# Own keys stored inside the second attention, bias rows and tree rows loaded at other places, shared buffers in the last two stages

**Profiler page.** The page is one execution under the profiler, slowest core; times in us unless marked ns, Lnnn a source line. Parts: engine busy times, 40 slices in busy tenths (PEclk is TensorE's granted clock), DMA queues, the critical chain, the costliest instruction groups (busy, mean ns, idle before and its releaser), DMA issues. The chain is left out here.

```text
span 3377.9 us, 51485 instructions
## 1 busy us (share of the span) xinstructions
PE 2837.0 (84%) x17143; PEld 2274.4 (67%) x17143; DVE 2198.2 (65%) x5915; ACT 1728.2 (51%) x3702; POOL 1135.3 (34%) x743
## 2 busy tenths in 40 slices
PE   4888888588786959999999995497999999998377
PEld 2454455266655738999999994375888888887276
DVE  3666666353353458888888873416888888886765
ACT  1444444132132228778888862223777677764047
POOL 1576767210030012111111100003676666663052
PEclk6999999678876979999999997697999999999678
DMA  4434341002101341011011000134211111110075
GB/s 103 118 95 113 94 111 33 6 2 76 53 1 45 106 132 34 24 32 32 17 32 32 22 1 18 41 108 152 64 56 64 50 56 60 59 50 18 0 204 153
DMA packets 158550, 208.08 MB, mean 62 GB/s; under 512 B 24971, under 2 KB 126260, under 8 KB 157788
## 3 DMA queue, kind: packets, MB, share of 16 engines
q1 hardware_dynamic: 150108, 175.43, 18.7%
q0 software_dynamic: 8192, 29.48, 3.2%
HBM read 146.43 MB, written 16.06 MB: 48 GB/s over the span
## 5 line engine op out<-in xcount | busy, mean ns | idle before, releaser
L720 POOL TENSOR_TENSOR sb_p_a<-sb_side_rows,sb_mask_rows 112x500 f32<-112x500 f32 x384 | 505.9, 1360 | 633.5 <-DMA sb_mask_rows<-mask 447.1
L753 DVE TENSOR_TENSOR sb_pt_lo<-ps,sb_pt_hi 125x448 fp32r<-125x448 f32 x800 | 495.9, 620 | 242.7 <-ACT sb_pt_hi L659 241.3
L659 ACT ACTIVATE sb_pt_hi<-ps 125x448 fp32r<-125x448 f32 x800 | 433.7, 542 | 280.6 <-PE ps L518 278.8
L506 PE MATMUL ps<-sb_ct_hi,sb_q_hi 128*112 128x500 f32 (+2 forms) x896 | 382.0, 426 | 21.8 <-DVE sb_part_max L767 15.1
L1218 POOL TENSOR_TENSOR sb_p_sum<-sb_p_sum,sb_p 125x896 f32<-125x896 f32 x160 | 335.4, 2097 | 67.4 <-ACT sb_p L1162 54.3
L1242 DVE TENSOR_REDUCE sb_part_max<-ps 112x1 f32<-112x500 f32 x384 | 244.8, 674 | 156.3 <-PE ps L1082 154.9
L700 POOL TENSOR_TENSOR sb_rows_in<-sb_rows_in,sb_gb 125x512 f32<-125x512 f32 x48 | 62.0, 1291 | 802.9 <-ACT sb_rows_in L650 802.9
L508 PE MATMUL ps<-sb_ct_lo,sb_q_hi 128*112 128x500 f32 (+2 forms) x896 | 325.6, 363 | 0.0
L507 PE MATMUL ps<-sb_ct_hi,sb_q_lo 128*112 128x500 f32 (+2 forms) x896 | 325.5, 363 | 0.0
L1162 ACT ACTIVATE sb_p<-ps 125x896 f32<-125x896 f32 x192 | 176.1, 918 | 242.2 <-PE ps L1057 237.1
L535 PE MATMUL ps<-sb_pt_hi,sb_cn_hi 125*128 125x448 f32 x800 | 296.8, 371 | 0.3 <-DVE sb_pt_lo L753 0.3
(11 more groups left out here) (337 smaller groups left out, 5608.8 us busy)
## 6 DMA issues: line engine op xcount, KB each, us to landing
sb_keys<-sb_k_high SPq DMA_DIRECT2D x128, 187.5 KB, 3.9
sb_q_lo<-qk SPq DMA_DIRECT2D x32, 448.0 KB, 3.3
sb_w<-f_w SPq DMA_DIRECT2D x48, 256.0 KB, 3.7
sb_ct<-ctxT SPq DMA_DIRECT2D x16, 750.0 KB
sb_keys<-sb_k_low SPq DMA_DIRECT2D x64, 187.5 KB, 4.0
sb_context<-ctx SPq DMA_DIRECT2D x16, 750.0 KB
sb_rows_in<-ctx SPq DMA_DIRECT2D x16, 750.0 KB
sb_raw<-ctxT SPq DMA_DIRECT2D x16, 750.0 KB, 4.2
```

Of the source, the lines that this page charges most:

```text
L506: pe.matmul(out, q_hi[j][:, rows], ct_hi[j][:, k0:k0 + kn], start=True, stop=False)
L659: act.activation(pt_hi[b][:], ps[0:KT, TURN_BANK + s % 2, 0:QW], ACT.Copy).then_inc(sg["pt_high"], 1)
L720: pool.tensor_tensor(p[slot_of(g, r)][:, k0:k1], side_rows[:, hp, k0:k1], mask_rows[:, k0:k1], ALU.add).then_inc(sg["biased"], 1)
L753: dve.tensor_tensor(pt_lo[b][:], ps[0:KT, TURN_BANK + s % 2, 0:QW], pt_hi[b][:].bitcast(F32), ALU.subtract).then_inc(sg["pt_low"], 1)
```

**Starting point.**

| | us |
|---|---|
| median of 3 runs | 3393.82 |
| lowest and highest | 3385.85, 3396.22 |
| the profiled execution, its time | 3379.74 |
| the profiled execution, its span | 3377.9 |

**Reference program.**

```python
x = x + _L0_xattn_ref(_layernorm(x), ctx_1024, ...)
x = x + _L0_ffn_ref(_layernorm(x), ...)
x = x + _L1_xattn_ref(ctx_1024, _layernorm(x), ...)
#   lat = layer_norm(latents, ln_l_g, ln_l_b); kv_input = concatenate([layer_norm(x), lat], axis=1)
x = x + _L1_ffn_ref(_layernorm(x), ...)
x = x + _L2_xattn_ref(_layernorm(x), ctx_1024, ctx_1024)
x = x + _L2_ffn_ref(_layernorm(x), ...)      # 8 experts, each takes its best tokens
x = x + _L3_xattn_ref(_layernorm(x), ctx_1024, fside_1x16xSxS2_0, mask_Bx1x1xS2_ff0, ...)
#   scores = q @ k + (attention_bias + attention_mask); probs = softmax(scores)
x = x + _L3_ffn_ref(_layernorm(x), ...)      # 4 trees, fan 4, depth 5: gelu of 4 logits a node, argmax picks the child
return x
```

**Modification.**

- The stage that stored the own keys is gone. The queue of the second attention issues the three stores behind the load of the first element's context rows, waits for all of them, and loads the first own keys then. The rows of the second element are loaded ahead of the query stores; its queries come behind them.
- The experts of the third layer issue the twelve transfers of bias rows and weights one or two at the start of each expert's step instead of all at the end.
- The fourth attention and the tree share one buffer. The rows of the tree's top levels are loaded at the end of the attention's queue, once all bias additions are done; their outputs are loaded in the tree's own stage.
- In the fourth attention the staged queries lie in the second half of the score buffers, and GpSimd waits for their stores ahead of the second group instead of the first group's fourth row.

```diff
--- before.py
+++ after.py
@@ -32,6 +32,10 @@
 E, DFF = 8, 512
 CAP = 2 * S // E
 TREE_P, FAN, DEPTH = 4, 4, 5
+TREE_TOP = 4
+TREE_NODES = (FAN ** TREE_TOP - 1) // 3
+TREE_OUT = FAN * D + FAN
+TREE_ROW = TREE_OUT + FAN * D
 G = (FAN ** (DEPTH + 1) - 1) // 3
 LN_EPS = 1e-5
 DMA = 16
@@ -351,7 +355,7 @@
             own_cols = [sb(f"own_cols{j}", [D, S]) for j in range(2)]
             gb = sb("gb", [KT, 2, D])
         else:
-            raw = sb("raw", [D, NT * D])
+            raw = kept["raw"]
         p_all = kept["p"] if side is not None else sb("p", [TP, P_SLOTS * NKP])
         p = [p_all[0:TP, u * NKP:(u + 1) * NKP] for u in range(P_SLOTS)]
         pt_hi = [sb(f"pt_hi{b}", [KT, QW], F32R) for b in range(T_BUFS)]
@@ -362,16 +366,16 @@
         total = sb("total", [TP, R])
         inverse = sb("inverse", [TP, R])
         select = sb("select", [R, R, TP])
-        spread = sb("spread", [D, QW])
-        minus = sb("minus", [D, D])
-        scaled = [sb(f"scaled{b}", [D, QW]) for b in range(2)]
+        spread = kept["spread"] if side is not None else sb("spread", [D, QW])
+        minus = kept["minus"] if side is not None else sb("minus", [D, D])
+        scaled = kept["scaled"] if side is not None else [sb(f"scaled{b}", [D, QW]) for b in range(2)]
         m_fold = kept["m_or_u"][:, 0:H * D].rearrange("p (h d) -> p h d", d=D)
         u_norm = kept["m_or_u"][:, 0:H * TP].rearrange("p (h q) -> p h q", q=TP)
         zt = kept["prologue"][:, 0:TOK]
         staged = [kept["prologue"][:, TOK + i * UNIT:TOK + (i + 1) * UNIT] for i in range(STAGED)]
         if side is not None:
             side_rows = side
-            mask_rows = sb("mask_rows", [TP, SK])
+            mask_rows = kept["mask_rows"]
         else:
             zeros = sb("zeros", [TP, 390])
 
@@ -450,7 +454,15 @@
                     sp.dma_start(mask_rows[:], d["mask"][n:n + 1, :].to_broadcast([TP, SK])).then_inc(
                         sg["mask_loaded"], DMA)
 
-                def load_own(n):
+                def store_own():
+                    z = kept["z"]
+                    for j in range(2):
+                        sp.dma_start(own_rows1.rearrange("(t j) q d -> j q t d", j=2)[j],
+                                     z[j * S:(j + 1) * S, :, :]).then_inc(sg["own_stored"], DMA)
+                    sp.dma_start(own_cols1.rearrange("b p q -> p b q"),
+                                 zt.rearrange("p (b q) -> p b q", q=S)).then_inc(sg["own_stored"], DMA)
+
+                def load_rows(n):
 
                     j = n % 2
                     if n >= 2:
@@ -458,19 +470,22 @@
                         sp.wait_ge(sg["t_low"], (NC + 1) * (n - 1))
                     sp.dma_start(rows_in[j][:, 0:SK // KT, :],
                                  ctx_rows[n].rearrange("(t p) d -> p t d", p=KT)).then_inc(sg[f"rows_loaded_{j}"], DMA)
+                    if n == 0:
+                        store_own()
+                        sp.wait_ge(sg["own_stored"], 3 * DMA)
                     sp.dma_start(rows_in[j][0:S, NT - 1, :], own_rows1[n]).then_inc(sg[f"own_loaded_{j}"], DMA)
                     sp.dma_start(own_cols[j][:], own_cols1[n]).then_inc(sg[f"own_loaded_{j}"], DMA)
-                    if n:
-                        load_q(n)
-
                 if own_keys:
                     sp.dma_start(gb[:], d["ln_m_row"]).then_inc(sg["affine"], DMA)
                     sp.wait_ge(sg["cleared"], 1)
-                    load_own(0)
+                    load_rows(0)
+                    load_rows(1)
                     sp.dma_start(select[:], d["negsel"][0:R, 0:R, :]).then_inc(sg["constants"], DMA)
                     store_all_q()
-                    for n in range(1, B):
-                        load_own(n)
+                    load_q(1)
+                    for n in range(2, B):
+                        load_rows(n)
+                        load_q(n)
                     return
                 load_t(0)
                 if side is not None:
@@ -487,6 +502,10 @@
                     load_n(n)
                     if side is not None:
                         load_mask(n)
+                into, of = kept["tree_early"]
+                sp.wait_ge(sg["biased"], GROUPS * R * NP)
+                sp.dma_start(into, of).then_inc(sg["tree_early"], DMA)
+                sp.wait_ge(sg["tree_early"], DMA)
 
             @block.tensor
             def _(pe):
@@ -711,7 +730,7 @@
                             for j in range(NP):
                                 if r == 0 and j == 0 and g % 2 == 0:
                                     pool.wait_ge(sg["mask_loaded"], DMA * (n + 1))
-                                if g == 0 and r == R - 1 and j == 0:
+                                if g == 1 and r == 0 and j == 0:
                                     pool.wait_ge(sg["q_product"], 4 * UNITS)
                                     wait_stored(pool, UNITS)
                                 if g >= 2:
@@ -1330,21 +1349,6 @@
             sp.wait_ge(sg["stored"], DMA)
 
 
-def stage_own_keys(c, z, zt):
-
-    nc, d, sg = c.nc, c.dram, c.stage("own")
-    with nc.Block() as block:
-        @block.sync
-        def _(sp):
-            c.clear_old(sp)
-            for j in range(2):
-                rows = d["ctx1"][:, SK:SK + S, :].rearrange("(t j) q d -> j q t d", j=2)
-                sp.dma_start(rows[j], z[j * S:(j + 1) * S, :, :]).then_inc(sg["stored"], DMA)
-            sp.dma_start(d["ctx1T"][:, :, SK:SK + S].rearrange("b p q -> p b q"),
-                         zt[:].rearrange("p (b q) -> p b q", q=S)).then_inc(sg["stored"], DMA)
-            sp.wait_ge(sg["stored"], 3 * DMA)
-
-
 def stage_qkv(c, layer, zt, q_t, k_t, v_ext, wo, wo_bias):
 
     nc, d, sg = c.nc, c.dram, c.stage("qkv")
@@ -1792,20 +1796,24 @@
                                 sg[f"context_{e}"], DMA)
 
                 def step(i, j, two_more, one_more):
+                    e = 2 * i + j
+                    if stats_of is None:
+                        for into, of in early[len(early) * e // E:len(early) * (e + 1) // E]:
+                            sp.dma_start(into, of).then_inc(sg["early_loaded"], DMA)
                     if two_more:
                         sp.wait_ge(sg["up_full"], i * 8 + 4 * (j + 1))
                         sp.dma_start(w1s[j][:], w1[:, i * 2 + (j + 2), :]).then_inc(sg[f"w1_{j}"], DMA)
                         sp.wait_ge(sg["down_full"], i * 2 + (j + 3))
                         sp.dma_start(w2s[j][:], w2[:, i * 2 + (j + 2), :, :]).then_inc(sg[f"w2_{j}"], DMA)
                         if stats_of is not None:
-                            e = i * 2 + j
                             sp.wait_ge(sg["stats"], e + 1)
                             sp.dma_start(context[j][:], d["ctx"][stats_of + e + 2].rearrange(
                                 "(t p) d -> p t d", p=KT)).then_inc(sg[f"context_{j}"], DMA)
 
                 emit(sp, before, step)
-                for into, of in early:
-                    sp.dma_start(into, of).then_inc(sg["early_loaded"], DMA)
+                if stats_of is not None:
+                    for into, of in early:
+                        sp.dma_start(into, of).then_inc(sg["early_loaded"], DMA)
                 if early:
                     sp.wait_ge(sg["early_loaded"], len(early) * DMA)
 
@@ -2122,7 +2130,13 @@
         -0.82215223, 0.17087277]
 
 
-def layer3_ffn(c):
+def tree_rows(c, row):
+
+    of = c.dram["tree_rows"].rearrange("(p n) r -> n p r", p=TREE_P)
+    return row[0:TREE_NODES, 0:TREE_P, 0:TREE_OUT], of[0:TREE_NODES, :, 0:TREE_OUT]
+
+
+def layer3_ffn(c, row):
 
 
 
@@ -2131,18 +2145,14 @@
         sb = alloc(c, st)
         z = sb("z", [TP, PAIRS, D])
         W = PAIRS * TREE_P
-        ROW = 2 * FAN * D + FAN
-        IN, BIAS, OUT = 0, FAN * D, FAN * D + FAN
-        TOP = 4
-        NODES = (FAN ** TOP - 1) // 3
+        ROW = TREE_ROW
+        IN, BIAS, OUT = 0, FAN * D, TREE_OUT
+        TOP, NODES = TREE_TOP, TREE_NODES
         PF = TREE_P * FAN
-        row = sb("row", [128, W, ROW])
         zt = row[:, W // 2 + 2, 0:TOK]
         top_out = sb("top_out", [NODES, TREE_P, FAN * D])
         logits = sb("logits", [TP, PAIRS, TREE_P, FAN, NODES])
-        early = row[0:NODES, 0:TREE_P, 0:OUT]
-        rows_of = d_rows = c.dram["tree_rows"].rearrange("(p n) r -> n p r", p=TREE_P)
-        stage_norm(c, c.x, z, zt, early=((early, rows_of[0:NODES, :, 0:OUT]), (top_out[:], d_rows[0:NODES, :, OUT:ROW])))
+        stage_norm(c, c.x, z, zt)
         nc, d, sg = c.nc, c.dram, c.stage("tree")
         ps = c.ps
         HALVES = 2
@@ -2203,6 +2213,8 @@
                 c.clear_old(sp)
                 sp.dma_start(platform[:], d["platform"]).then_inc(sg["constants"], DMA)
                 sp.dma_start(fan_less[:], d["fan_less"]).then_inc(sg["constants"], DMA)
+                sp.dma_start(top_out[:], d["tree_rows"].rearrange("(p n) r -> n p r", p=TREE_P)[0:NODES, :, OUT:ROW]).then_inc(
+                    sg["top_out"], DMA)
 
```

(30 more changed lines are left out.)

**Outcome.** The kernel now needs 0.83% less time.

| | before | after |
|---|---|---|
| median of 5 runs, us | 3396.22 | 3371.63 |
| lowest and highest, us | 3385.85, 3406.49 | 3361.38, 3376.51 |
| the profiled execution, time and span, us | 3379.74, 3377.9 | 3363.95, 3362.1 |

The two medians lie 24.6 us apart. The ratio of after to before, which is estimated from the single runs and not from the two medians, is 0.9917 with a 95% interval of 0.9898 to 0.9937: 28 us less, between 21 and 35. The kernel became faster, and the time lies in the predicted range.

The account below looks back on a forecast made before the run. The span was taken as a sequence of stages, so a wait at a stage's end costs the whole kernel; 11 + 8.5 + 0 = 19.5 us less, from 3393.8 to about 3374 us, range 3362 to 3386.

Parts of the forecast that it names:

- The loads behind the experts: End of the third layer's experts: issuing bias rows and weights earlier removes about 11 us of VectorE's 11.45 us idle time.
- The tree's top rows: Stage boundary before the tree: loading the rows inside the attention cuts 8.96 us of VectorE idle to about 0.4, 8.5 us less.
- The own keys: Second attention: removed storing stage (8.47 us idle) and ScalarE's 10.91 us wait cancel against later query stores: 0, give or take 5 us.
- The forecast for the first query store: Second attention: the first query store moves from 1224.99 to about 1235 us, and the scores with it.
- the serial one: Second attention's queue: own-key stores stand behind a 750 KB load and the queue waits for them, about 9 + 7.5 us.
- The risk that was named: Second attention: serial stores delay queries 20 us and more, TensorE's clock falls, both gains are eaten: 3396 us; slower 0.04.
- The later wait of the bias additions: Bias additions: their later wait meets no engine that was waiting for it, so 0 us.

**Why the prediction was right.**

The prediction was 3374 us, 19.5 us less than before, from three stage boundaries. The medians were 3371.6 us against 3396.2 us; by the ratio the kernel takes 28 us less (21 to 35), and 25 us less (18 to 32) when both kernels were timed again. The main cause of the gain is that two transfer waits at the ends of stages are gone, behind the experts (11.1 us of idle time) and before the tree (8.6 us). With both put back, and all the rest of the change kept, the ratio to the kernel before was 0.9998 (0.9982 to 1.0014).

**The loads behind the experts: right, 11 us.** The prediction said that the 11.45 us in which VectorE had nothing to do behind the experts were a wait for bias rows and weights of the fourth attention, issued last, and nothing else. Spread over the experts' steps, the same transfers left 0.32 us. With the late loads put back alone the idle time was 12.22 us again, and the ratio to the kernel before 0.9962. The last four weights took 22.5 to 26.9 us from issue to landing where they stood behind eight bias rows; after the change the last of them landed 9.3 us after its issue at 2256.95, some 11 us before the experts' end. The experts' own weights kept arriving in time, as forecast: the first of an expert's two products waited for its weights 8.7 us in all before and 8.6 us after, twice in each.

**The tree's top rows: right, 8.5 us.** The prediction said that the 8.96 us of idle time before the tree were the load of the rows of its top levels and that 0.4 us would be left; 0.36 us were left. With the load put back alone it was 9.70 us, and the ratio 0.9963. The rows are now loaded at 3067.2 us, when the last bias addition has ended and the attention runs for another 29 us; a transfer of 685 KB fits in there. Their outputs, now loaded in the tree's own stage, did not lengthen it visibly (256.0 us before, 256.7 after).

**The own keys: right in sum, with one term too large.** The own keys of the second attention are now stored by its own queue, and the stage that stored them is gone. The prediction set the removed stage and the early load of the second element's rows against the stores that now come one after another with the first load, and took the sum as zero, give or take 5 us; that they cancel was assumed there and not worked out. From the last copy of the normalisation ahead to the first split of the context rows on VectorE it took 57.7 us before, 57.8 and 58.8 us in two executions after, and 58.2 us with the own stage and the old order of the queue put back. What cancels is this: the 8.1 us at the boundary are won, the queries are stored 6.0 us later (23.2 instead of 17.1 us after the copy), so the first scores are read 7.9 us later (48.5 instead of 40.6 us after it), and ScalarE's wait of 10.9 us for the second element's rows is gone. The first exponential starts 52.0 us after the copy in both profiles: before, it was held up by the rows, after, by the scores. The forecast for the first query store was 27 us after the copy; it was 23.2 us. The term that was too large is the serial one: 16.5 us were added up from two separate durations (9 for the load, 7.5 for the stores), and the two together took 13.2 us, and up to 14.2 us in the other kernels with the stores inside. With the second rows loaded late again, the store moved 5.5 us forward and ScalarE's wait came back with 10.5 us, and the stretch was 58.8 us. The two chains, that of the queries and that of the rows, end at about the same time, and shortening one leaves the other.

The Trainium skill, in DMA: Bandwidth & Descriptors, section "Two DMAs through the same engine are not ordered", says that a transfer which reads what an earlier one writes has to wait for the earlier one's semaphore, and that one queue for both is no substitute. That is the reason why the queue's wait for the own stores could move but not vanish. The trace shows what it costs once a load of 750 KB stands in front of them: the stores' wait ended 12.9 us after their issue (1214.23 to 1227.09), where the stage of their own needed 7.8 us (1208.53 to 1216.34).

**The risk that was named: it came in part.** The strongest way to a slower kernel was said to be that the queries are pushed back by 20 us and more and that TensorE's granted clock falls while it waits. The queries were pushed back by less, but TensorE did wait 13.6 us for buffers and its clock did fall: from 20 to 30 us after the copy it was granted 0.50 instead of 1.00, in the 10 us behind that 0.75 instead of 1.00, and the same 115 matmuls of the stretch were busy 39.4 instead of 35.5 us. No cost of it shows in the stretch, as the first exponential starts no later after the copy than before the change, when the missing rows held it up.

**The later wait of the bias additions: not quite nothing, perhaps.** GpSimd waits for the query stores at another place in the fourth attention, and the prediction put that at zero. The fourth attention with its normalisation took 819.0 us before and 819.1 us after, but the normalisation was 2.5 us shorter and the attention 2.7 us longer. From the end of this normalisation to the end of the tree's normalisation it was 810.5 us in the one profiled execution of the kernel before (without the idle time in front of the tree), and 811.8 to 813.2 us in seven of kernels with the shared buffers and the later wait. So the zero may be wrong by 1 to 3 us. No run put this part back, and the buffers changed with it, so its cause stays open.

**What the sum leaves open.** The two boundaries are 19.7 us in the traces. The ratios say 28 and 25 us, with intervals of 21 to 35 and 18 to 32; the medians of both comparisons lie 25 us apart. The second interval holds 19.7, the first does not quite. With both waits put back no difference to the kernel before was left, so a third part that works without them is unlikely. Between a profiled execution of that kernel and one of the changed kernel, each close to its median, 19.2 of 24.1 us lay in the two waits and 4.6 us in the part ahead of the second attention, which has the same instructions in both. Whether the remaining 5 us are such chance or a cost that an idle boundary has elsewhere was not settled.

**What to carry to other kernels.**

Where every engine has to finish before the next stage starts, look for the first instruction of each stage with idle time in front of it and ask what the transfer queue was still doing. Here a load for a later stage that was issued last held up every engine until it had landed, and the same load issued between the steps of a matmul-bound stage, whose own weights left the queue time, cost nothing that the traces show. Moving a store and its wait into the next stage saved nothing, as the transfers that this stage needs first then stood behind that wait. A gain of under 1% is better read from the two or three stretches that a change touches than from the difference of two spans, of which untouched stretches can take several microseconds either way.

**What the runs showed of the hardware.**

The idle time behind the experts was expected to cost more than itself, because TensorE's granted clock falls to the lower of its two levels (1.2 of 2.4 GHz) while it waits: the normalisation behind it took 16.6 us before (granted clock 0.50) and 14.0 us after (0.60). But the clock also fell around the same place without the idle time, where TensorE had stood still for only 2.5 us ahead of the next stage. In three further profiled kernels with 0.3 us between the stages, the changed kernel run again, the one with the second rows late and the one with the tree's loads put back, this normalisation took 16.6 us at the lower level; with the own stage put back it took 14.7 us (0.57). So without the idle time it was quicker in two of five executions, by 2.5 and 1.8 us, and with it, in three executions, always 16.6 us. The 2.5 us are no fixed gain of the change; they depend on when the clock fell in that execution. The Trainium skill, in TensorE: Matmul & The Clock Gate, section "What's actually happening", says that the gate looks at activity on a grid of its own that is not tied to the kernel's start; that agrees with a fall at a different point of the same instruction stream in each execution.

The part of the kernel up to the second attention, with the same instructions in every kernel here, ended between 1207.8 us and 1221.5 us in eight profiled executions. That spread, 13.7 us, is more than either of the two removed waits. The profiled execution of the kernel before (3379.74 us) was quicker than every timed run of this kernel in the three comparisons (46 runs, 3382.63 us and up), so the difference of the profiled spans, 15.8 us, understates the gain.
